# Moving small transfers to other queues and places, writing squares by head, folding eps into the statistics, and reading GELU's high half in place

## What was changed

Setup: on SyncE's queue the bias rows are issued right behind the first five loads, and the other loads follow; the biases are loaded first on ScalarE's queue and split first on DVE. The gammas are stored, and attention's gain is loaded, on ScalarE's queue. The first modulation is done in two halves, and the query-key product multiplies by the weight's high part first. Statistics: each 9-wide record carries a third group of zero mean whose last element holds C times eps, so that the aggregate gives the variance with eps, and the addition of eps goes. The squares are written by head, so that the head sums read consecutive elements. GELU's output is kept for a whole block as fp32, and TensorE reads its upper 16 bits (every second bf16) as the high part; the cast goes. The places of nearly all stages in the engines' orders are renumbered.

```diff
+X_FIRST = ((HI, HI), (LO, HI), (HI, LO))
...
         def load_first(t):
             load(cond_sb[:], cond, cond_here)
             load(ada1[:], w_ada1, ada1_here)
             load_x(0)
             load(qk_full[:], w_qk, qk_here)
             load(v_full[:], w_v, v_here)
+
+        def load_rest(t):
             load_x(1)
...
-            (load_first, (0,)),
-            (place_rows, (1,)),
-            (load_linear, (2,)),
-            (store_gammas, (5,)),
+            (load_first, (1,)),
+            (load_rest, (3,)),
+            (place_rows, (2,)),
+            (load_linear, (4,)),
             (load_fc2, (8,)),
...
+            load(bias_full[:], biases, biases_here)
             load(m.columns[:], columns, m.columns_here)
             load(heads_in[:], head_scale.to_broadcast([P, H]), heads_here)
-            load(bias_full[:], biases, biases_here)
...
+        def store_gammas(t):
+            act.wait_ge(gammas_made, 1)
+            for s in range(SEQ):
+                act.dma_start(m.gammas[s].rearrange("l n c -> n l c"),
+                             gamma_rows[slice(s, B, SEQ)].rearrange("n (l c) -> n l c", l=2)).then_inc(m.gammas_stored, 16)
...
+            (store_gammas, (34,)),
...
+            pool.memset(m.stats[:, :, 6:8], 0.0).then_inc(m.consts_made, 1)
+            pool.memset(m.stats[:, 0:8, 8:9], C * 1e-6).then_inc(m.consts_made, 1)
+            pool.memset(m.stats[:, 8:12, 8:9], C * 1e-5).then_inc(m.consts_made, 1)
...
-            (load_gain, (10,)),
-            (stack_qk, (3, 4, 6, 7, 9, 12, 13, 14)),
+            (stack_qk, (0, 5, 6, 7, 9, 10, 11, 13)),
...
+        def load_gain(t):
+            act.wait_ge(m.gammas_stored, 16 * SEQ)
+            for s in range(SEQ):
+                act.dma_start(gain[s * L:(s + 1) * L], m.gammas[s:s + 1, 0].to_broadcast([L, TILES, C])).then_inc(gain_here, 16)
...
-            act.activation(squares[a][:], ps_qk[a], ACT.Square).then_inc(squared, 1)
+            act.activation(by_head(squares[a][:]), in_turn(ps_qk[a]), ACT.Square).then_inc(squared, 1)
...
+            (load_gain, (38,)),
...
-            after(pe, m.w_qk_made, t.n == 0)
-            for i, (xs, ws) in enumerate(SPLITS):
+            after(pe, m.w_qk_high_made, t.n == 0)
+            for i, (xs, ws) in enumerate(X_FIRST):
+                after(pe, m.w_qk_made, t.n == 0 and ws == LO)
...
-            dve.bn_stats(stats[a][:], t.rows(m.x_all).rearrange("p j n -> p (j n)")).then_inc(stats_made, 1)
+            dve.bn_stats(stats[a][:, 0:6], t.rows(m.x_all).rearrange("p j n -> p (j n)")).then_inc(stats_made, 1)
...
-            dve.bn_aggr(mean_var[a][:], stats[a][:]).then_inc(mean_made, 1)
-            dve.wait_ge(mean_made, t.n + 1)
-            dve.tensor_scalar(var_eps[a][:], mean_var[a][:, 1:2], 1e-6, None, ALU.add).then_inc(var_eps_made, 1)
+            dve.bn_aggr(mean_var[a][:], stats[a]).then_inc(mean_made, 1)
...
-            dve.tensor_reduce(by_part(sums[a][:]), of_heads(squares[a][:]), X_AXIS, ALU.add).then_inc(summed, 1)
+            dve.tensor_reduce(sums[a][:], squares[a][:].rearrange("p (h e) -> p h e", e=HD), X_AXIS, ALU.add).then_inc(summed, 1)
...
+def by_head(a):
+    return a.rearrange("p (x g e) -> p x e g", e=HD, g=G_)
...
-    h = sb("h", [P, 2, N])
-    h_split = sb("h_split", [P, 2, F_CHUNKS, N], BF16)
+    h = sb("h", [P, F_CHUNKS, N])
+    h_low = sb("h_low", [P, F_CHUNKS, N], BF16)
...
+    def h_high(a, f):
+        return h[a][:, f].bitcast(BF16)[:, 1::2]
...
-                        last = pe.matmul(ps_y[:, i], h_split[a][:, hs, f, i * P:(i + 1) * P], m.w_fc2[:, ws, f],
+                        part = h_high(a, f) if hs == HI else h_low[a][:, f]
+                        last = pe.matmul(ps_y[:, i], part[:, i * P:(i + 1) * P], m.w_fc2[:, ws, f],
                                          start=False, stop=(f == F_CHUNKS - 1 and k == 2))
...
-        def h_high(pair):
-            def stage(t):
-                dve.wait_ge(h_made, t.n * F_CHUNKS + 2 * pair + 2)
-                reuse(dve, fc2_done, t, 2)
-                dve.tensor_copy(h_split[t.slot(2)][:, HI, 2 * pair:2 * pair + 2], h[pair % 2][:]).then_inc(h_hi_made, 1)
-            return stage
-
         def h_low_even(pair):
             def stage(t):
-                dve.wait_ge(h_hi_made, t.n * FPAIRS + pair + 1)
-                dve.tensor_tensor(h_split[t.slot(2)][:, LO, 2 * pair], h[pair % 2][:, 0], h_split[t.slot(2)][:, HI, 2 * pair],
-                                  ALU.subtract).then_inc(h_lo_even, 1)
+                a, f = t.slot(2), 2 * pair
+                dve.wait_ge(h_made, t.n * F_CHUNKS + f + 1)
+                reuse(dve, fc2_done, t, 2)
+                dve.tensor_tensor(h_low[a][:, f], h[a][:, f], h_high(a, f), ALU.subtract).then_inc(h_lo_even, 1)
             return stage
```

More of the change, by code:

```diff
@@ L336, in place_rows @@
                              ).then_inc(m.rows_here, 16)
[L338 to L342, removed]
         def load_fc2(t):
@@ L376, in qk_high @@
             act.wait_ge(qk_here, 16)
-            act.activation(m.w_qk[:, HI], qk_full[:], ACT.Copy).then_inc(qk_high_made, 1)
+            act.activation(m.w_qk[:, HI], qk_full[:], ACT.Copy).then_inc(m.w_qk_high_made, 1)
         def v_high(t):
@@ L397, in scalar @@
             (heads, (1,)),
+            (store_gammas, (34,)),
             (qk_high, (4,)),
[L399 to L403, removed]
+            (v_high, (7,)),
+            (high(m.w_proj, proj_full[:], proj_here), (25,)),
+            (high(m.w_fc1, fc1_full, fc1_here), (35,)),
+            (high(m.w_fc2, fc2_full, fc2_here), (74,)),
+            (qvk3_high, (85,)),
         ]
@@ L466, in gpsimd @@
             (cleared, (1,)),
[L467 to L478, removed]
+            (head_mask, (20,)),
+            (proj_low, (21,)),
+            (fc_low(m.w_fc1, 2, 0), (22,)),
+            (fc_low(m.w_fc1, 2, 1), (26,)),
+            (fc_low(m.w_fc1, 2, 2), (27,)),
+            (fc_low(m.w_fc1, 2, 3), (29,)),
+            (fc_low(m.w_fc2, 3, 0), (39,)),
+            (fc_low(m.w_fc2, 3, 1), (40,)),
+            (fc_low(m.w_fc2, 3, 2), (41,)),
+            (fc_low(m.w_fc2, 3, 3), (43,)),
+            (qvk3_low(0), (49,)),
+            (qvk3_low(1), (50,)),
         ]
@@ L487, in turn_cond, with modulation1, modulation2 @@
             last.then_inc(products, 1)
-        def modulation(at, weight, here):
-            def stage(t):
[L491 to L495, removed]
+        def modulation1(t):
+            pe.wait_ge(cond_t_made, 1)
+            pe.wait_ge(ada1_here, 16)
+            for k, to in enumerate((ps_mod, ps_shift)):
+                for n in range(NC_):
                     for c in range(NC_):
-                        cols = slice((at + to) * B, (at + to + 1) * B)
-                        last = pe.matmul(ps_mod[:, cols], weight[:, c, to * P:(to + 1) * P], cond_t[:, c, :],
+                        last = pe.matmul(to[:, n * B:(n + 1) * B], ada1[:, c, (k * NC_ + n) * P:(k * NC_ + n + 1) * P], cond_t[:, c, :],
                                          start=(c == 0), stop=(c == NC_ - 1))
                 last.then_inc(products, 1)
-            return stage
+        def modulation2(t):
+            pe.wait_ge(ada2_here, 16)
+            pe.wait_ge(m.modulation1_made, 1)
+            for k in range(2 * NC_):
+                for c in range(NC_):
+                    last = pe.matmul(ps_mod[:, k * B:(k + 1) * B], ada2[:, c, k * P:(k + 1) * P], cond_t[:, c, :],
+                                     start=(c == 0), stop=(c == NC_ - 1))
+            last.then_inc(products, 1)
         def gammas(t):
             pe.wait_ge(ada_gamma_here, 16 * 2)
+            pe.wait_ge(m.modulation1_made, 2)
             for c in range(NC_):
@@ L532, in tensor @@
             (turn_cond, (0,)),
[L533 to L538, removed]
+            (modulation1, (1,)),
+            (gammas, (9,)),
+            (modulation2, (18,)),
+            (embedding, (19,)),
+            (carry_norm3_qv, (20,)),
+            (carry_norm3_k, (23,)),
         ]
@@ L654, in vector @@
             (shift_of_scores, (4,)),
[L655 to L666, removed]
+            (split_biases, (0,)),
+            (scales1, (9,)),
+            (shifts1, (10,)),
+            (qk_low, (15,)),
+            (v_low, (18,)),
+            (gammas, (34,)),
+            (modulations2, (42,)),
+            (modulations3, (43,)),
+            (carry_biases3, (45,)),
+            (fold_norm3, (46,)),
+            (fold_gain(0), (83,)),
+            (fold_gain(1), (84,)),
+            (place_biases3, (90,)),
         ]
@@ L682, in sem @@
         return ctx.enter_context(nc.semaphore(f"a_{name}"))
-    stats = sb("stats", [P, 6], F32, 4)
+    stats = [m.stats[:, i] for i in range(4)]
     mean_var = sb("mean_var", [P, 2], F32, 4)
-    var_eps = sb("var_eps", [P, 1], F32, 4)
     rstd = sb("rstd", [P, 1], F32, 4)
@@ L756, in sync @@
     def sync(sp):
[L757 to L760, removed]
         def stack_qk(t):
```

(89 more changed lines are left out.)

188 lines of the change are left out of this document (87 added, 101 removed).

## The program it belongs to

```python
def _L0_cond_ref(x, cond, ...):
    ada = (silu(cond) @ ada_w.T + ada_b).reshape(B, 1, 6, C)
    gamma1, gamma2, scale1, scale2, shift1, shift2 = [ada[:, :, i] for i in range(6)]
    x1 = _ln(x) * (scale1 + 1.0) + shift1                       # eps 1e-6
    q, k, v = split_heads(x1 @ mat_qkv_w.T + qkv_bias)          # 16 heads of 16
    q = _l2norm(q) * exp(minimum(scale_mul, log(100)))
    k = _l2norm(k)
    o = softmax(q @ k.T) @ v
    x = x + (o @ proj_w.T + proj_b) * gamma1
    x2 = _ln(x) * (scale2 + 1.0) + shift2
    h = gelu(x2 @ fc1_w.T + fc1_b)                              # 1024 wide
    return x + (h @ fc2_w.T + fc2_b) * gamma2

def _L1_cond_ref(x, emb, gate_msa, ...):
    xn = layer_norm(x, norm_g, norm_b)                          # eps 1e-5
    q = softmax(xn @ Wq + bq, over the channels of a head)
    k = softmax(xn @ Wk + bk, over the rows)
    y = q @ (k.T @ (xn @ Wv + bv))
    scale, shift = split(silu(emb) @ emb_W + emb_b)
    h = silu(layer_norm(y, sn_g, sn_b) * (1.0 + scale) + shift) @ out_W + out_b
    return x + gate_msa * h
```

## Where the time went without the edit

| | |
|---|---|
| measured time, median of 3 | 202.12 us (201.6 to 203.92) |
| the profiled execution | 202.84 us, span of its slowest core 201.1 us (others from 194.9) |
| PE busy | 156.3 us, 78% |
| weight loads (PEld) | 117.2 us, 58% |
| DVE, ACT, POOL busy | 130.3, 110.7, 102.6 us |
| L1302, the second feed-forward product | 192 matmuls, 22.1 us; 192 weight loads, 18.8 us, mean 98 ns |
| L1029, the head sums on DVE | 8 of 1074 ns |
| chain that ended last | PE 49%, SyncE's queue 19%, DVE 8%, DMA 7% (bias_rows 6%) |
| clocks of the cores | 0.920 to 0.966, mean granted |

### Profiler output for the unedited kernel

How to read it: one execution, slowest core, us unless ns; L and a number is a source line. 1 busy time by engine, 2 the same in 40 slices (tenths; PEclk the granted TensorE clock), 3 DMA queues, 4 the chain that set the end, 5 groups by cost and what they waited for, 6 DMA issues and landing times.

```text
span 201.1 us, 4419 instructions; the slowest of 8 cores (194.9 to 201.1 us)
## 1 busy us (share of the span) xinstructions
PE 156.3 (78%) x1526; PEld 117.2 (58%) x1526; DVE 130.3 (65%) x340; ACT 110.7 (55%) x285; POOL 102.6 (51%) x166
## 2 busy tenths in 40 slices
PE   0084286999898506798999999999999898886762
PEld 0071042595477504587878878778877794554531
DVE  6267054794988304457787898698688748766551
ACT  4143028776777530465781468588579725773320
POOL 8036124925810004458579863666476265373572
PEclk9999999996999965769999999999999999998799
DMA  1899930004256999650000005300000000000022
GB/s 46 266 293 342 296 105 2 0 7 104 59 120 162 194 215 163 138 113 0 5 3 0 2 3 143 69 0 0 5 0 3 2 0 26 3 18 13 2 80 78
DMA packets 19736, 15.48 MB, mean 77 GB/s; under 512 B 13751, under 2 KB 17393, under 8 KB 19202
## 3 DMA queue, kind: packets, MB, share of 16 engines
q1 hardware_dynamic: 19374, 15.14, 30.0%
q10 hardware_dynamic: 340, 0.06, 0.2%
HBM read 10.96 MB, written 1.08 MB: 60 GB/s over the span
## 4 chain that ended last, share of the span: by engine, by line
PE 49%; SPq 19%; DVE 8%; DMA 7%; issue 6%; POOL 6%; ACT 3%; POOLq 0%; DVEq 0%; ACTq 0%
PE banks L1288 8%; PE banks L1302 8%; DMA bias_rows<-s_bias_parts 6%; SPq L777 6%; SPq L305 5%; SPq L773 5%; PE banks L1637 4%; PE banks L960 4%; PE banks L1716 3%; PE banks L975 3%; PE banks L1651 2%; POOL w_qvk L461 2%; PE banks L1693 2%; PE banks L1675 2%; PE banks L1661 2%
## 5 line engine op out<-in xcount | busy, mean ns | idle before, releaser
L1288 PE MATMUL banks<-f_x_split,w_fc 128*128 128x256 bf16 x192 | 22.6, 273 | 0.0
L1302 PE MATMUL banks<-w_fc,f_h_split 128*128 128x256 bf16 x192 | 22.1, 273 | 0.0
L1302 PEld LDWEIGHTS banks<-w_fc,f_h_split 128*128 128x128 bf16 x192 | 18.8, 98 | 2.1
L1288 PEld LDWEIGHTS banks<-f_x_split,w_fc 128*128 128x128 bf16 x192 | 18.5, 98 | 2.7
L809 POOL TENSOR_TENSOR x_all<-x_all,a_branch 128x256 f32<-128x256 f32 x8 | 6.3, 792 | 23.6 <-DVE a_branch L1067 23.6
L960 PE MATMUL banks<-w_qk,a_x_split 128*128 128x512 bf16 x48 | 15.1, 464 | 2.8 <-POOL a_x_split L804 2.8
L1249 ACT ACTIVATE f_h<-banks,columns 128x256 f32<-128x256 f32 x32 | 13.3, 473 | 5.7 <-PE banks L1288 4.8
L1207 POOL TENSOR_TENSOR f_h_split<-f_h,f_h_split 128x256 bf16<-128x256 f32 x16 | 12.4, 784 | 7.6 <-DVE f_h_split L1349 7.6
L1029 DVE TENSOR_REDUCE a_sums<-a_squares 128x32 f32<-128x512 f32 x8 | 8.6, 1074 | 7.5 <-ACT a_squares L836 7.5
L790 POOL TENSOR_TENSOR a_rstd<-a_var_eps,minus_half 128x1 f32<-128x1 f32 x8 | 4.4, 551 | 15.0 <-DVE a_var_eps L1015 15.0
L873 ACT ACTIVATE a_e<-banks,minus_shift 128x1024 f32<-128x1024 f32 x8 | 8.9, 1114 | 5.2 <-PE banks L941 5.2
(11 more groups left out here) (179 smaller groups left out, 444.6 us busy)
## 6 DMA issues: line engine op xcount, KB each, us to landing
s_fc_full<-in_w_fc SPq DMA_DIRECT2D x2, 1024.0 KB, 11.7
a_k_stack<-a_qk_t SPq DMA_DIRECT2D x24, 64.0 KB, 2.2
a_q_stack<-a_qk_t SPq DMA_DIRECT2D x12, 128.0 KB, 2.3
s_ada<-in_w_ada SPq DMA_DIRECT2D x2, 512.0 KB, 10.8
x_all<-in_x SPq DMA_DIRECT2D x4, 256.0 KB, 9.3
a_gain<-gammas SPq DMA_DIRECT2D x2, 512.0 KB, 13.1
f_gain<-gammas SPq DMA_DIRECT2D x2, 512.0 KB, 16.3
a_gain<-in_cond SPq DMA_DIRECT2D x2, 512.0 KB, 5.9
```

What stands on the lines that cost most here:

```text
L1288: last = pe.matmul(ps_h[pair % 2][:, i], m.w_fc1[:, ws, c, f * P:(f + 1) * P], x2_split[a][:, xs, c], start=(k == 0 and c == 0), stop=(k = ...
L1302: last = pe.matmul(ps_y[:, i], h_split[a][:, hs, f, i * P:(i + 1) * P], m.w_fc2[:, ws, f], start=False, stop=(f == F_CHUNKS - 1 and k == 2))
```

## Timing with the edit

Change in run time: -7.4%.

The changed kernel took 187.83 us (median of 4, 186.25 to 188.8) against 203.02 us of the kernel before beside it (201.6 to 204.03): a ratio of 0.9264, 95% interval 0.9156 to 0.9372, some 15 us less. The profiled execution's span is 186.3 us, its cores 179.8 to 186.3.

The account below looks back on a forecast made before the run. PE was taken as close to full from 100 to 180 us (busy 156.3 of 201.1), so only idle time in two places could go. Sum: 202 - 8 - 8 - 3 - 2 = 181 us, range 175 to 189.

Parts of the forecast that it names:

- the start: First query-key product: bias rows land before it ends, input split earlier, so it starts at 14 to 16, uncut; about 8 us.
- the middle: 67 to 84 us: early gamma store and gain load remove most of the first residual's wait, 8 us, plus some 3 us.
- the tail: End of the kernel, where single waits count: casts and eps additions off DVE give about 2 us.
- attention earlier lets feed-forward fill the gaps: Moving attention earlier was said to let feed-forward fill the gaps; no size of its own was given.
- 3 us of low clock: 70 to 100 us, PEclk 0.77 and PE busy 20.83: some 3 us of low clock go too.
- a lighter DVE: 100 to 130 us, PE busy 29.57 of 30 us: taking casts and eps additions off DVE gives little there.
- The strided weight load: L1302: should cost nothing, 98 ns under a 115 ns matmul; otherwise 128 loads slow by 300 ns, 38 us more, 219 us.

## Afterwards

### Why the prediction was right, and which terms were off

The forecast was 181 us with 175 to 189, faster with a chance of 0.95; the kernel took 187.83 us against 203.02. Direction and range held; the gain that was summed up, 21 us, was about 6 us too large.

The main cause of the outcome is the moved transfers: the bias rows issued ahead of the large loads, and the gammas stored and attention's gain loaded early on ScalarE's queue. With them alone, on the old arithmetic and the old orders of the engines, the kernel took 192.68 us, a ratio of 0.9449 to the kernel before (204.97 us beside it), which is some 11 of the 15 us. The new arithmetic alone gave a ratio of 0.9896, some 2 us.

The traces show where the remainder lies. The time to the first feed-forward product, as a mean over the cores, fell from 93.1 us to 82.3 us with the transfers alone and did not fall with the arithmetic alone (93.8 us), but is 77.0 us in the changed kernel. So some 5 us of that stretch go with the new orders of the stages and the split of the first products, which were not run alone; that they cause them is concluded from this remainder only. Behind that product the 2 us of the arithmetic are not seen in the changed kernel.

There was luck in the range. Of the 21 us forecast, 8 were for the start, 11 for the middle and 2 for the tail. Measured were about 6 for the bias rows, 3 to 4 for the gammas, nothing for the tail, and the 5 us of orders and split products, for which the forecast had only the remark that attention earlier lets feed-forward fill the gaps, without a number. Without these the kernel stands at 192.68 us, outside the range of 175 to 189.

- The start, forecast at 8 us: the first query-key product waited 4.60 us for the bias rows and ended past 26 us. With the rows issued ahead of the eight large loads it ran uncut. Putting them back alone cost 5.9 us (193.69 us). The mechanism was right. The term was about 2 us too large: the product started at 17.15 us and not at 14 to 16 (18.60 before, 18.2 with the transfers alone). The steps before it hardly moved forward: the first normalised input was begun on ScalarE at 12.52 us where it had been at 12.95, and the product still waited 1.84 us for GpSimd to split its input (2.75 before).
- The middle, forecast at 8 us of waiting and 3 us of low clock: this is the term that was mis-sized. The first residual's wait of 8.3 us for attention's gain did go. Putting the gammas back on SyncE's queue brought a wait of 7.23 us back, but cost only 2.9 us in all (190.77 us; 4.1 us by the ratios to the kernel before), since at its new place the 1 MB of the gain is in flight together with the first score stack, the copies of queries and keys that the first scores need: on the slowest core the first scores waited 7.12 us for q_stack, at a DMA share of 1.06, and the mean granted clock of the 6.7 us behind that idle time was 0.62, so TensorE ran most of them at the lower of its two levels, 1.2 GHz. Five of the eight cores waited so, 3.7 to 7.1 us. On the other three the gain's load was issued 0.2 to 0.3 us behind the last copy of the stack: their first scores did not wait, their clock from 48.3 to 55 us was 1.00, and they reached the first feed-forward product at 73 us and not at 78 to 80. The forecast counted the wait that ends and not what the earlier transfer would meet. The Trainium skill, DMA: Bandwidth & Descriptors, "Issuing engines are not separate DMA queues", says that transfers run on the same 16 DMA engines whichever engine starts them, and the trace agrees: another queue saved the waiting in SyncE's order, and no bandwidth. Loading the gain a little later, behind the first exponentials, took the first scores' wait away and put 3.12 us before a later stack; the time, 186.34 us (183.8 to 187.13), can't be told from 187.83.
- The forecast said that the rest of the kernel, where TensorE is nearly full, gives little from a lighter DVE. That was right: from the first feed-forward product to the end it took 105.7 us before and 105.9 us after, with DVE busy 76.4 and 63.8 us (slowest cores).
- The 2 us forecast for the tail are the size that the new arithmetic alone showed (that part shrank from 105.5 to 103.6 us on the old orders), but they were not seen in the changed kernel, which took 106.0 us there.
- What the forecast did not see: in the new orders the arithmetic is not optional. With all of it undone there, the kernel took 201.5 us, the gain gone, because the part behind the first feed-forward product went from 106.0 to 117.4 us; the cast of GELU's high part alone cost 8.9 us (196.73 us; 7.6 us by the ratios), and with a deeper fp32 buffer behind GELU 3 of these came back (193.74 us). The old arithmetic in the old orders needs no such time (105.8 us, with the transfers moved). The likely reading is that a fixed order of stages is laid out for given durations: put another step of 0.5 us between GELU and the low parts into it, and every stage placed behind that step on the same engine waits too. The casts were run at one choice of places only, so a better place in the new orders is not excluded. Undoing a part in the changed kernel therefore priced its fit to the order; adding it to the kernel before priced what it brings.
- The strided weight load that was named as the way to the other side cost nothing: 98 ns for the packed load and for every second bf16. The Trainium skill, SBUF — State Buffer, "Door 1: The DMA port swizzle", gives full bandwidth as long as consecutive accesses share a 16-byte line; four of these values lie in one, and the trace agrees.

### What to carry to other kernels

When a transfer is moved forward to end a wait, look up what else is in flight at its new place: here a wait of 8.3 us turned into one of 7.1 us elsewhere on the slowest core, and only 3 to 4 us were won. Look at every core: whether the large load was issued just ahead of the small copies or just behind them, by less than 2 us, went with whether a core waited. A part of a change that is undone inside a kernel with fixed engine orders shows what the orders need, not what the part is worth; run it alone on the kernel before as well, since the two answers were 13.7 and 2 us here. Add up what the parts give alone, and where the sum falls short, cut the span to see in which stretch the remainder lies. When idle time stands far ahead of the part where TensorE is full, cut the span at that point: the gain has to come from ahead of it, unless the full part itself gets less to do.

### What the runs showed of the hardware

ScalarE's Square of 128x512 fp32 took 597 ns with consecutive writes and 1035 ns with writes 64 bytes apart, while DVE's sum over the same 512 elements took 1074 ns with reads 16 bytes apart and 682 ns with consecutive ones. So the new layout moved the cost from DVE to ScalarE and did not lower it: 1671 ns for the pair before, 1717 ns after. The Trainium skill, SBUF — State Buffer, "Door 1: The DMA port swizzle", names a penalty for each access that goes to a new 16-byte line; both strided cases do that with every element, and both were the slower ones. The same section counts 4 fp32 as how far one can stride for free; here the reads 4 fp32 apart took 1074 ns against 682, and the measurement decides.

These are the two rows of GpSimd's subtraction in the changed kernel and before:

```profile
L1224 POOL TENSOR_TENSOR f_h_low<-f_h 128x256 bf16<-128x256 f32 x16 | 10.5, 668 | 4.9 <-ACT f_h L1264 4.9
L1207 POOL TENSOR_TENSOR f_h_split<-f_h,f_h_split 128x256 bf16<-128x256 f32 x16 | 12.4, 784 | 7.6 <-DVE f_h_split L1349 7.6
```

The subtraction for the low part, with the high part read in place from every second bf16, took 668 ns where it had taken 784 ns with the packed one; part of that may be less contention with DVE, which no run here separates.
